# Queries ahead of the keys, keys stacked by key half, and layer 1's weights split one group sooner

**Profiler page.** One profiled execution on the slowest core, in us unless ns is written; L12 is line 12 of the kernel. 1 busy time (PEld: TensorE's weight loads), 2 busy tenths in 40 slices (PEclk: granted clock), 3 DMA queues, 4 the chain that ended last, 5 costly groups with the idle time before them and its releaser, 6 DMA issues.

```text
span 191.8 us, 4217 instructions; the slowest of 8 cores (188.5 to 191.8 us)
## 1 busy us (share of the span) xinstructions
PE 176.4 (92%) x1649; PEld 143.9 (75%) x1650; DVE 142.4 (74%) x314; ACT 120.8 (63%) x212; POOL 59.7 (31%) x70
## 2 busy tenths in 40 slices
PE   7298989999999999999999999999999989987783
PEld 7045977777777789888887888878788878884672
DVE  3136799979899897884869788757678896384993
ACT  5253769998976056379465766757467796086330
POOL 8017580000867920000004622435233464200000
PEclk9858999999999999999999999999999999999999
DMA  6992768859969400000000000000005000000000
GB/s 131 197 235 55 176 154 192 197 134 365 415 224 311 200 3 0 0 0 0 5 3 2 0 0 3 0 0 5 0 0 217 5 2 3 0 3 0 3 0 27
DMA packets 5251, 15.68 MB, mean 82 GB/s; under 512 B 1008, under 2 KB 2032, under 8 KB 4336
## 3 DMA queue, kind: packets, MB, share of 16 engines
q1 hardware_dynamic: 4800, 15.21, 27.5%
q10 hardware_dynamic: 432, 0.20, 0.5%
HBM read 11.09 MB, written 0.13 MB: 59 GB/s over the span
## 4 chain that ended last, share of the span: by engine, by line
PE 56%; DVE 16%; SPq 11%; DMA 8%; issue 4%; POOL 2%; ACT 2%; DVEq 0%; POOLq 0%; ACTq 0%
SPq L367 10%; PE ps_t L549 8%; PE ps_j L532 7%; PE ps_t L543 7%; PE ps_o L659 7%; PE ps_s L608 7%; DMA t_ctxT<-ctxT_dram 4%; DMA t_wk<-wk_dram 4%; PE ps_s L532 3%; PE ps_s L705 3%; PE ps_j L543 2%; PE ps_t L800 2%; PE ps_s L825 2%; PE ps_o L532 2%; PE ps_o L543 2%
## 5 line engine op out<-in xcount | busy, mean ns | idle before, releaser
L885 ACT ACTIVATE t_probs<-t_probs,t_negmax 128x1024 f32<-128x1024 f32 x32 | 37.0, 1155 | 8.3 <-DVE t_negmax L1121 8.2
L897 ACT ACTIVATE t_pt<-ps_t 128x512 f32<-128x512 f32 x43 | 24.0, 597 | 12.1 <-PE ps_t L549 12.0
L549 PE MATMUL ps_t<-t_ident,t_probs 128*128 128x128 f32 x216 | 29.9, 276 | 0.8 <-DVE t_pt L1141 0.8
L549 PEld LDWEIGHTS ps_t<-t_ident,t_probs 128*128 128x128 f32 x216 | 24.3, 140 | 6.7 <-issue 3.1
L659 PE MATMUL ps_o<-t_pt,t_v 128*64 128x128 f32 (+1 forms) x416 | 23.1, 279 | 0.9 <-DVE t_attn L1155 0.9
L1121 DVE CUSTOM_DVE_ANT_0 t_probs<-ps_s,t_mask_bias 128x1024 f32<-128x1024 f32 x16 | 19.4, 1219 | 2.3 <-PE ps_s L592 2.2
L659 PEld LDWEIGHTS ps_o<-t_pt,t_v 128*64 128x64 f32 (+1 forms) x416 | 16.5, 124 | 5.3 <-issue 4.2
L478 POOL TENSOR_TENSOR t_w_fp<-t_w_fp,t_wblk 128x512 bf16<-128x512 bf16 x12 | 12.7, 1058 | 24.7 <-DVE t_w_fp L1374 24.7
L1121 DVE CUSTOM_DVE_ANT_0 t_probs<-ps_s,t_fside 128x1024 f32<-128x1024 f32 x16 | 19.4, 1214 | 0.4 <-PE ps_s L608 0.4
L451 POOL TENSOR_SCALAR t_rec_wide<-t_rec 128x128 f32<-128x128 f32 x12 | 4.0, 336 | 44.1 <-DVE t_rec L1132 27.8
L721 PE MATMUL ps_t<-t_clock 128*128 128x128 bf16 x214 | 14.5, 235 | 2.8 <-POOL t_clock L391 1.0
(11 more groups left out here) (247 smaller groups left out, 432.8 us busy)
## 6 DMA issues: line engine op xcount, KB each, us to landing
t_w_raw<-w_ff_dram SPq DMA_DIRECT2D x3, 1024.0 KB, 9.2
t_k<-t_k_hi SPq DMA_DIRECT2D x16, 128.0 KB, 2.4
t_k<-t_k_lo SPq DMA_DIRECT2D x16, 128.0 KB, 2.4
t_wk<-wk_dram SPq DMA_DIRECT2D x1, 1024.0 KB, 7.6
t_wq<-wq_dram SPq DMA_DIRECT2D x1, 1024.0 KB, 6.3
t_wv<-wv_dram SPq DMA_DIRECT2D x1, 1024.0 KB, 9.7
t_wp<-wp_dram SPq DMA_DIRECT2D x1, 1024.0 KB, 6.0
t_ctxT<-ctxT_dram SPq DMA_DIRECT2D x2, 256.0 KB, 6.2
```

The lines of the kernel that those rows point to most:

```text
L549: mm = pe.transpose(bank[:, i * P:(i + 1) * P], piece, eye)
L885: act.activation(probs[:, t % NB, :], probs[:, t % NB, :], ACT.Exp, scale=-1.0, bias=negmax[:, n, t:t + 1], accum_out=den[:, n, t:t + 1]). ...
L897: act.activation(pt[:, g % 2, t % L.side, chunks, :].rearrange("p c q -> p (c q)"), turn_bank(L, t, half)[0], ACT.Copy).then_inc(s["copyac ...
```

**Old kernel.**

- time, three runs: 193.44 us median (192.84 to 194.69)
- profiled execution: 193.55 us, span of its slowest core 191.8 us
- TensorE busy: 176.4 us, 92% of the span
- VectorE, ScalarE, GpSimd busy: 142.4, 120.8, 59.7 us
- chain that ended last: TensorE 56%, VectorE 16%, SyncE's issues 11%, DMA 8%

**Computes.**

```python
# layer 0: 16 heads of 16 features; x is (128, 256) on a core, ctx is (1024, 256)
n = layernorm(x)
q, k, v = n @ wq.T + bq, ctx @ wk.T + bk, ctx @ wv.T + bv
s = q_h @ k_h.T / sqrt(16); s = where(mask, s, -1e9)         # per head h
x = x + tanh(g0) * (softmax(s) @ v_h -> all heads -> @ wo.T + bo)
x = x + tanh(g1) * (clip(round(layernorm(x) / act_scale), -127, 127) * act_scale @ (ternary - 1).T + bias)
# layer 1: 16 heads of 64 features, an additive bias, keys and values again from ctx
x = x + tanh(g2) * attention(layernorm(x), ctx, Wq, Wk, Wv, Wp, bias)
x = x + tanh(g3) * nvfp4_gated_feed_forward(layernorm(x))
```

**Change tried.** The queries' weights and all key weights are loaded first, then the context in two loads, one for each half of its features. The queries are projected and turned before the keys, with short runs of dummy matmuls between. Of the second 128 key features, the first 512 keys are projected in the front and the other 512 within the attention (head 0), in banks other than the scores' own. A pair's keys are stacked as high and low of the first 512 keys and high and low of the last 512, so each transfer has half the bytes (still 32 of them), and the queries' high and low parts become two tiles of 128 rows; scores take four matmuls of 64 rows, two of them on each half of the rows. Splits of the context move between VectorE, ScalarE and GpSimd. `rows`, the ternary weights and layer 1's key weights are issued between the stacks of the first and the second key features, layer 1's value weights right behind the second. GpSimd splits layer 1's weights one group of heads sooner, and the tanh of the gates moves to head 6.

```diff
-SPLIT = (range(0), range(4, 6), range(6, 8), range(0), range(8, 12))
+SPLIT = (range(4, 6), range(6, 8), range(8, 10), range(10, 12), range(0))
-OWN_BANKS = 1
-CLOCK = (36, 72, 30, 60, 16, 8)
+OWN_BANKS = 2
+CLOCK = (40, 72, 30, 60)
+FRONT_CLOCK = (8, 14, 14)
+TCLOCK = (16, 8)
...
+        def keys_bank0(c, half):
+            return ps_s[:, 0, half * 512:(half + 1) * 512] if c == 0 else (ps_o, ps_j)[half][:, :]
...
 # SyncE
-            sp.dma_start(wk0_sb[:, :, 0:P], wk0[:, :, 0:P]).then_inc(LD["wk0"], 16)
+            for name in ("wq0", "wk0"):
+                load(name)
             for c in range(DC):
-                sp.dma_start(ctx[:, c, 0:512], ctxT[:, c, 0:512]).then_inc(LD["ctxT0_%d" % c], 16)
-            sp.dma_start(ctx[:, :, 512:SK], ctxT[:, :, 512:SK]).then_inc(LD["ctxT1"], 16)
-            sp.dma_start(wk0_sb[:, :, P:D], wk0[:, :, P:D]).then_inc(LD["wk0"], 16)
-            for name in ("wq0", "wv0", "mask"):
-                load(name)
-            sp.dma_start(T["rows"][:, :], rows.partition_broadcast(P)).then_inc(LD["rows"], 16)
-            for name in ("w_tern",):
+                sp.dma_start(ctx[:, c, :], ctxT[:, c, :]).then_inc(LD["ctxT%d" % c], 16)
+            for name in ("wv0", "mask"):
                 load(name)
             for c in range(DC):
-                sp.wait_ge(G["k0hi"], 2 * c + 2)
+                if c:
+                    sp.dma_start(T["rows"][:, :], rows.partition_broadcast(P)).then_inc(LD["rows"], 16)
+                    load("w_tern")
+                    load("wk1")
                 for i in range(P // w):
                     p = c * (P // w) + i
-                    for part, src in enumerate((k0_hi, k0_lo)):
-                        if part == 1:
-                            sp.wait_ge(G["k0lo"], 2 * c + 2)
-                        for at in (part * w, (part + 2) * w):
+                    for half in range(2):
+                        for part, (src, made) in enumerate(((k0_hi, "k0hi"), (k0_lo, "k0lo"))):
+                            sp.wait_ge(G[made], 2 * c + half + 1)
+                            at = 2 * w * half + w * part
                             sp.dma_start(k0[at:at + w, p, :].bitcast(F32),
-                                         src[i * w:(i + 1) * w, c, :].bitcast(F32)).then_inc(K0S[p], 16)
+                                         src[i * w:(i + 1) * w, c, half * 512:(half + 1) * 512].bitcast(F32)
+                                         ).then_inc(K0S[p], 16)
             load("wo0")
-            load("wk1")
+            load("wv1")
             for p in range(PAIRS):
                 sp.wait_ge(K0S[p], 64)
-            for name in ("wq1", "wv1", "fside"):
+            for name in ("wq1", "fside"):
                 load(name)
...
 # GpSimd
+            for i in (2, 3):
+                raw, hi, _ = part_tiles(i)
+                pool.wait_ge(LD["ctxT%d" % PARTS[i][1]], 16)
+                pool.tensor_scalar(hi, raw, 1.0, 0.0, ALU.mult, ALU.add).then_inc(G["parthi1"], 1)
+            low_context(1, "ctxlo")
...
+            low_context(2, "part")
+            low_context(3, "part")
-            pool.tensor_scalar(mask_bias[:, :], mask_u8[:, :], -MASKED, MASKED, ALU.mult, ALU.add
-                               ).then_inc(G["maskbias"], 1)
...
 # TensorE: scores0
-                for half in range(2):
-                    cols = slice(half * 512, (half + 1) * 512)
-                    mm = pe.matmul(ps_s[:, t % 2, cols], q0[:, h, p, :], k0[:, p, cols], start=True, stop=True)
+                for part, q in enumerate((q0_hi, q0_lo)):
+                    for half in range(2):
+                        rows = slice(half * P // 2, (half + 1) * P // 2)
+                        mm = pe.matmul(ps_s[:, t % 2, half * 512:(half + 1) * 512], q[rows, h, p, :], k0[rows, p, :],
+                                       start=(part == 0), stop=(part == 1))
...
 # TensorE: the front
             raise_clock(CLOCK[0])
-            pe.wait_ge(LD["wk0"], 16)
-            first_keys0()
+            pe.wait_ge(LD["ident"], 16)
+            pe.wait_ge(G["xn"], 1)
+            turn(ps_o, columns(xn), T["ident"][:, :]).then_inc(G["turn_x"], 1)
+            raise_clock(FRONT_CLOCK[0], ps_s[:, 1, 0:P])
...
+            raise_clock(FRONT_CLOCK[1], ps_s[:, 1, 0:P])
+            for half in range(2):
+                turn_queries0(half)
+            raise_clock(FRONT_CLOCK[2], ps_s[:, 1, 0:P])
+            pe.wait_ge(LD["wk0"], 16)
+            first_keys0()
             pe.wait_ge(G["wk0part"], 2)
-            second_keys0(0).then_inc(G["k0"], 1)
-            turn_queries0(0)
-            second_keys0(1).then_inc(G["k0"], 1)
-            turn_queries0(1)
+            second_keys0(0)
             fill(L0, ("V", 0, 0))
+            fill(L0, ("V", 0, 1))
...
 # VectorE: the front
+            for half in range(2):
+                raw_queries0(half)
+            for h in range(2):
+                low_queries0(h)
+            raw, hi, lo = part_tiles(0)
+            dve.wait_ge(G["k0"], 1)
+            dve.wait_ge(G["parthi"], 1)
+            dve.tensor_tensor(lo, raw, hi.bitcast(F32), ALU.subtract).then_inc(G["ctxlo"], 1)
+            for half in range(2):
+                low_keys0(0, half)
...
+            dve.tensor_scalar(mask_bias[:, :], mask_u8[:, :], -MASKED, MASKED, ALU.mult, ALU.add
+                              ).then_inc(G["maskbias"], 1)
+            low_keys0(1, 0)
...
 # VectorE: between0
+                if t == 0:
+                    take_values0(3)
+                if t == 1:
+                    low_keys0(1, 1)
```

More of the change, by code:

```diff
@@ L91 @@
 STEPS[11] = (5,)
-FILL0 = [[("V", 0, 3)]] + [[] for _ in range(HEADS - 1)]
 BETWEEN0 = (13, 14, 15)
+TANH0 = 6
 MIDST = [[unit for unit in units if unit[0] == "V"] for units in FILL]
@@ L200, in build @@
             pt0 = sb("pt0", [P, 2, L0.side, KC, P], stack=here)
-            k0 = sb("k0", [P, PAIRS, SK], F32R, here)
+            k0 = sb("k0", [P, PAIRS, SK // 2], F32R, here)
+            q0_lo = sb("q0_lo", [P, 2, PAIRS, P], F32R, here)
+            sb("behind_q0_lo", [P, 2 * PAIRS * P], stack=here)
             v0 = sb("v0", [P, KC, HEADS, L0.width], stack=here)
-            q0 = sb("q0", [P, 2, PAIRS, P], F32R, here)
+            q0_hi = sb("q0_hi", [P, 2, PAIRS, P], F32R, here)
             tern_in = sb("w_tern", [P, DC, D], I32, here)
@@ L249, in build @@
             "y0", "res0", "turn_rec", "xint", "turn_int", "xintT", "ff0", "turn_x",
-            "k1", "k1hi", "k1lo", "parthi", "ctxlo", "part", "q1", "q1hi", "q1lo", "j", "v1out",
+            "k1", "k1hi", "k1lo", "parthi", "parthi1", "ctxlo", "part", "q1", "q1hi", "q1lo", "j", "v1out",
             "wblkmax", "gmax", "wscale", "wover", "wsquare", "wgrid", "wfp4",
@@ L253, in build @@
             "final", "out")}
-        LD = {n: sem("ld_" + n) for n in [*loads, "rows", "ctxT0_0", "ctxT0_1", "ctxT1", "gate", "up", "down"]}
+        LD = {n: sem("ld_" + n) for n in [*loads, "rows", "ctxT0", "ctxT1", "gate", "up", "down"]}
         K0S = [sem("k0_pair%d" % p) for p in range(PAIRS)]
@@ L399, in split @@
                 raw, hi, lo = part_tiles(i)
-                if i < 4:
-                    pool.wait_ge(G["k0"], 2)
-                elif i == 4:
+                if i == 4:
                     pool.wait_ge(G["j"], KC // 2)
+                    pool.wait_ge(G["k0"], 2 * DC)
                     pool.wait_ge(G["q0lo"], 4)
@@ L409, in split, with low_context @@
                     pool.tensor_scalar(hi, raw, 1.0, 0.0, ALU.mult, ALU.add).then_inc(G["parthi"], 1)
-                pool.wait_ge(G["parthi"], i + 1)
+                pool.wait_ge(G["parthi"], i - 1)
                 pool.tensor_tensor(lo, raw, hi.bitcast(F32), ALU.subtract).then_inc(G["part"], 1)
+            def low_context(i, done):
+                raw, hi, lo = part_tiles(i)
+                _, c, half = PARTS[i]
+                pool.wait_ge(G["k0"], half + 1)
+                pool.wait_ge(*((G["parthi1"], c + 1) if half else (G["parthi"], c + 1)))
+                pool.tensor_tensor(lo, raw, hi.bitcast(F32), ALU.subtract).then_inc(G[done], 1)
+            for i in (2, 3):
[3 more added lines that the diff above has]
+            low_context(1, "ctxlo")
             pool.wait_ge(LD["wv0"], 16)
             pool.tensor_scalar(wv0_hi[:, :, :], wv0_sb[:, :, :], 1.0, 0.0, ALU.mult, ALU.add).then_inc(G["wv0hi"], 1)
-            for i in (2, 3):
-                split(i)
             pool.wait_ge(G["wv0hi"], 1)
@@ L420, in _ @@
                                ).then_inc(G["wv0lo"], 1)
-            pool.wait_ge(LD["mask"], 16)
-            pool.tensor_scalar(mask_bias[:, :], mask_u8[:, :], -MASKED, MASKED, ALU.mult, ALU.add
-                               ).then_inc(G["maskbias"], 1)
-            low, scaled = slice(P // 2, P), q0_raw[P // 2:P, 0:512]
+            low_context(2, "part")
+            low_context(3, "part")
+            scaled = q0_raw[:, 0:512]
             pool.wait_ge(LD["cols"], 16)
```

(81 more changed lines are left out.)

11 lines of the change are left out of this document (4 added, 7 removed).

**Estimate beforehand.** The prediction took the front up to the second scores as the bound: 3.3 us gained, less 0.7 for a late low part, less a 1.9 us reciprocals wait, net 0.7 to 1.5; 193.4 less 1.2 is 192.2 us, range 189.6 to 194.4.

**Outcome.** Change in run time: +3.8%.

| | before | after |
|---|---|---|
| median time, four runs each | 193.73 us | 200.81 us |
| ratio, 95% interval | | 1.0383 (1.0338 to 1.0428) |
| span of the slowest core, profiled execution | 191.8 us | 201.0 us |
| spans of all eight cores | 188.5 to 191.8 us | 194.7 to 201.0 us |

The account below looks back on a forecast made before the run.

Parts of the forecast that it names:

- The full clock for the key projection: Front, TensorE kept busy before the keys: a projection product of 512 keys, 1.75 us at half clock, takes half that.
- I estimate the last first-feature low keys at 15.5 us: Front: the last low part of the first key features is ready at 15.5 us instead of 18.8.
- The second scores at about 21.9: End of the front: the second scores start at about 21.9 us instead of 25.2, 3.3 us gained.
- Each head's scores should cost the same: Attention scores: two 64-row matmuls span 0.40 us, two of 128 rows 0.72, so four of 64 rows cost no more.
- It waits 1.9 us: TensorE, second group's reciprocals: wanted near 49.7 us, behind value-weight splits ending at 51.6, so it waits 1.9 us.
- the other side's case: Layer 1's value weights take 9.7 us to land, second reciprocals come 1.2 us later, kernel 194.6 us; over 1% slower: 0.17.
- One late low part of the keys (0.7 us): Busy first heads: one late low part costs 0.7 us on VectorE, leaving 2.6 us of the gain.
- The rest of the kernel is only shifted: Beyond the front and the reciprocals' wait: the rest only shifts, so a net 0.7 to 1.5 us gain stays.

**Why the prediction was wrong.**

It forecast 192.2 us, at most 194.4; the kernel took 200.8 us against 193.7, a ratio of 1.0383 (1.0338 to 1.0428). No one step makes the 7.1 us. The main cause is that GpSimd splits layer 1's weights ahead of reciprocals that TensorE needs, and stands there waiting for the load: TensorE waited 3.33 us for them on the slowest core, and its clock fell behind the wait. With these loads and splits alone moved back, the loads behind the first layer's key stacks, the changed kernel took 198.2 us, ratio 1.0232: 2.9 us less. The order of the splits alone gave 2.7 us of that (ratio 1.0246). With GpSimd's front reordered as well, so that the first value tile need not wait, it took 196.2 us, ratio 1.0131: another 2.0 us. Scores in four matmuls of 64 rows, put alone into the kernel before, cost 1.7 us (ratio 1.0086; its scores leave out the cross products, its matmuls have the count and shapes of the changed kernel's). Some 0.9 us are left (1.0131 less 1.0086, with overlapping intervals); loading x first was worth about 1.0 us, with overlapping intervals too, so that may be it and isn't shown. That the parts add up, measured on different kernels, is assumed.

- **The full clock for the key projection: right.** Two products had spanned 3.50 us at half the clock; after, four span 3.65 us.
- **"I estimate the last first-feature low keys at 15.5 us": wrong.** They came at 17.9, against 18.8 before. The queries now stand ahead of the keys, so the keys hang on x, which arrived at 4.62 us on the slowest core and at 2.94 before, while SyncE's larger loads ran beside it. Three runs of dummy matmuls take 2.6 us of TensorE in the same chain; the first two run mostly beside ScalarE's copies, and the third holds the keys up by 0.8 us.
- **"The second scores at about 21.9": wrong, and this is the step that cost the gain.** They came at 26.6, against 25.2. The sum followed the keys, but TensorE's own order had changed: two value tiles now stand ahead of the first scores, where there was one. The second half of the second keys, 1.5 us of TensorE, left that path, and a value tile of 1.5 us took its place. Both tiles wait for GpSimd, which makes the context's low part first and the value weights' low part last. On average over the cores the first value tile starts at the same time as before:

| mean of 8 cores, us | first value tile | first scores |
|---|---|---|
| before | 19.66 | 21.17 |
| after | 19.69 | 23.65 |
| loads and splits moved back | 19.65 | 22.87 |
| the same, value weights split first | 17.97 | 21.49 |

- **No term for the clock behind a wait: a miss.** TensorE idled 1.6 us ahead of that tile, and five of eight cores then ran at a granted clock of 0.66 to 0.77 between 20 and 25 us, which cost each 1.5 us. With GpSimd's old order of splits and the same idle time two cores did, and dummy matmuls in the gap held all eight at 1.00 and took 1.9 us off that kernel (ratios 1.0246 and 1.0148); whether by this clock alone isn't shown, as its slowest core was not one of the two. Behind the later wait for reciprocals the slowest core ran at 0.50 from 60 to 65 us, another 2.3 us, 0.70 us of it a further wait.
- **"Each head's scores should cost the same": wrong.** The pair of 64-row matmuls does run together, as forecast, but the slot of a head grew from 0.57 to 0.66 us, since the weight load for the next work, which is of 128 rows, no longer begins under the scores. The Trainium skill has this in "TensorEngine Tiling (Array Packing)", section "Key Properties": changing the tiling mode drains TensorE. The trace agrees, with 0.36 us of idle weight loads where the kernel before had none, and 0.09 us lost a head. The forecast compared lengths of matmuls, not the distance from one group to the next.
- **"It waits 1.9 us" for the second reciprocals: right in kind, too small where it counts.** It waited 3.33 us on the slowest core and 4.45 on another; on the other six it waited 1.40 us at most. The value weights were issued at 45.6 us and not 39.8, since the last stacks wait for the low part of the late keys, which was made at 35.8 us; and they took 9.8 us to arrive, the figure that stood only in the other side's case. Undoing the order of splits alone took the wait away and gave 1.4%. The range ended at 194.4, short of the 194.6 of that other side, and the terms as written leave a gain of 0.7 us where 1.2 was taken.
- **"One late low part of the keys (0.7 us)": no cost seen.** From the first scores to the first group's reciprocals core 0, the slowest, took 22.62 us, as it did in the kernel before with the scores of 64 rows alone.
- **What the sum had no term for: the queue.** Stacks of the second key features are issued behind layer 1's key weights. In the profiled run of the changed kernel no core waited for them. But when, with the old order of splits, the first layer's value weights were split first and the front came 2 us sooner, six of eight cores waited 0.55 to 3.50 us for the scores of head 8 and the time stayed at 199.3 us, ratio 1.0294; with 2 MB ahead of the stacks, seven waited, up to 6.28 us, and the kernel took 204.6 us. With the load behind the stacks none did. So the front's gain could not have reached the end in full while that load stood there.
- **The rest of the kernel is only shifted: right.** Layer 1 began 9.4 us later on the slowest core, and its span is 9.2 us longer.

**What to carry to other kernels.**

Follow the change along the order of the engine that waits, and not along the data that gets ready sooner: name for each of its instructions what it now stands behind. Moving a large load forward in a queue that also feeds the near future trades one wait for another, and a wait of TensorE may be paid twice, by the clock behind it. When parts may hide each other, put one part alone into the kernel before, and undo another alone in the kernel after; a front made 2 us sooner showed nothing (199.3 us), nor did it with the load behind it moved (199.2 us), until GpSimd's splits had also left VectorE's rounding (196.2 us).

**What the runs showed that was not expected.**

- Two 64-row matmuls on separate row halves take the time of one (0.40 us for a pair of 512 columns), yet the change back to 128 rows cost 0.09 us each time: over 16 heads that is 1.4 of the 1.7 us measured.
- VectorE's first rounding instruction, of 256 columns, took 1.34 us where it takes 0.35, beside a split of 1.29 us on GpSimd. Moving GpSimd's work away from a wait put it onto VectorE's critical chain and cost 1.6% (ratios 1.0293 and 1.0131).
- x, 128 KB, issued at the same 0.73 us, arrived 1.7 us later on the slowest core, beside another engine's larger loads. Issued ahead of those loads by SyncE it was there by 2.8 to 3.5 us on every core.
